# Number ramps of two VectorE comparisons moved from SBUF to PSUM in a two-layer graph network kernel

## The chip, the cores and the metric

The kernel runs on one core of a Trainium2 chip. The metric is the device time of one execution in microseconds (us); of several runs the median is given. Before the change three runs took 2354.84, 2360.38 and 2361.22 us, so the median is 2360.38 us.

## The reference

A graph of 6250 nodes with 64 features and 200000 edges goes through two layers, each added to its input. Both begin with a layer norm and a ReLU. The edges come sorted by destination.

```python
h = jnp.maximum(_layernorm(x), 0.0)
# layer 0: four basis matrices, mixed by the edge's type, weighted by the edge
msg = einsum('ebo,eb->eo', einsum('ei,bio->ebo', h[src], weight), w_comp[etype]) * edge_weight[:, None]
x = x + relu(segment_sum(msg, dst) + bias)
# layer 1: two mean aggregations over the same edges
h = jnp.maximum(_layernorm(x), 0.0)
def sage(x, W_l, b_l, W_r):
    mean = segment_sum(x[src], dst) / maximum(count(dst), 1)[:, None]
    return mean @ W_l + b_l + x @ W_r
h1 = relu(sage(h, W1_l, b1, W1_r))
x = x + sage(h1, W2_l, b2, W2_r)
```

## The kernel before

Edges are cut into tiles of 128, and four tiles make a group. There are 392 groups, in 49 steps of 8. The main loop (`aggregate(0)`, written once for each engine as a loop over the steps with the 8 groups unrolled) does two jobs side by side.

**Layer 0.** For each group, GpSimd (POOL in the profile) gathers the rows of `h[src]` from DRAM with four indirect DMAs, one per tile (`gather_group`, L576 to L584; the issue is L581). The buffer `rows` has a place for each of the 8 groups of a step, so a group's gathers wait only for TensorE to have used the same place one step earlier (`mm_done`) and for ScalarE to have written the indices (`idx_ready`, `copy_idx`, L647). VectorE makes a one-hot of each edge's node within a window of 24 nodes: `hot = (iota == rel)` (L1128), 128x96 in f32, where `iota` holds 0 to 23 in SBUF and `rel` lies in SBUF. It multiplies `hot` by the edges' four coefficients, which lie in PSUM (`weigh`, L987), and TensorE multiplies gathered rows by these weights (`products`, L1383). VectorE adds the sums of the group before into `acc` (`add_sums`, L1107).

**The adjacency matrix.** For layer 1 the kernel builds the dense count matrix of edges (sources by destinations) in windows of 8 destinations, 16 windows to a step, so two to a group. SP loads each window's edge keys. VectorE makes, in `window_hots` (L1071 to L1091), for each of a window's three sets of 128 edges (`WVIS`) a row one-hot, `row_hot = (iota_l == key)` (L1077), 128x128, and a column one-hot, `col_hot = (iota_q == key)` (L1089), 128x392. `iota_l` and `iota_q` are ramps in f16 in SBUF; the key is one number per partition, given as a scalar operand; the result is bf16 in SBUF. TensorE multiplies the two (`window`, L1366), ScalarE reads the result out of PSUM twice (L729, L732). A group has thus six L1077 and six L1089 on VectorE, in turns; a step has 48 of each. `row_hot` and `col_hot` have two places, one for each window of a group, and VectorE waits (`win_mm`) until TensorE has used a place.

**In between.** One block of 128 nodes per step is carried on to the second layer's input (`blk_layer`, `blk_norm`, `blk_split`, L1017 to L1063), which puts small VectorE instructions between those of `window_hots`; and TensorE already multiplies finished halves of the matrix (`early_sums`, L1416).

**Order on VectorE within a group** is as written (L1113 to L1168): `types_to_hot` (L969) and `blk_sums` (L1011) in a step's first group only, `window_keys` (L1002), `hot` (L1128), `window_hots` of the first window, `weigh` (L987), `window_hots` of the second window, in the last group the coefficients of the next step (L975), `add_sums` (L1107).

After the loop the dense phase multiplies the finished matrix twice (`sage_dense`, L1494) and writes the output. Before the loop VectorE turns the integer ramps that GpSimd wrote into floats (L901 to L905), copies four transposed tiles out of PSUM (L912) and tests the input (L916, L917). The lines that matter:

```python
iota_l = sb("iota_l", [P, P], f16)                       # L142
coef = ps[:, 2, ST * NB:2 * ST * NB]                     # L253, columns 128 to 255 of PSUM bank 2
dve.tensor_copy(iota_l[:, :], iota_l_i[:, :])            # L904
dve.tensor_scalar(row_hot[:, j, v, :], iota_l[:, :], keys[:, 2 * u + j, v, 1:2], None, ALU.is_equal)   # L1077
dve.tensor_tensor(hot[:, u % 2, :, :], iota_w, rel...to_broadcast([P, TPG, WIN]), ALU.is_equal)        # L1128
```

Of the kernel before, what the change touches and what calls it, by code (L numbers as in the profile page):

```python
# [6 lines left out]
def gnn_kernel(nc, x, src, dst, etype, weight_e, w_basis, w_comp, bias,  # L7
# [21 lines left out]
    f16, f8 = mybir.dt.float16, mybir.dt.float8e4  # L29
    ALU, ACT, AX = mybir.AluOpType, mybir.ActivationFunctionType, mybir.AxisListType.X  # L30

    P = 128
    N, D = x.shape
    E = src.shape[0]
    NB, NR = w_basis.shape[0], w_comp.shape[0]
    HID = w1_l.shape[1]
    EPS = 1e-5
    TPG = 4
    WIN = 24
# [18 lines left out]
    ST = U * TPG  # L58
# [33 lines left out]
    with ExitStack() as ctx:  # L92
        def sb(name, shape, dt):
            return ctx.enter_context(nc.sbuf_tensor(name, shape, dt))
# [42 lines left out]
        def in_arena_win(n, dt):  # L137
            win_used[0] += n
            return arena_win[:, win_used[0] - n:win_used[0]].bitcast(dt)

        wbase = in_arena_win(NW, f32)
        iota_l = sb("iota_l", [P, P], f16)  # L142
        iota_q = sb("iota_q", [P, WCOL], f16)
        keys = sb("keys", [P, WPS, WVIS, 2], f32)
        key_rel = sb("key_rel", [P, 2, 2, WVIS], f32)
        row_hot = in_arena_win(WVIS * P, bf16).rearrange("p (j v c) -> p j v c", j=2, v=WVIS)
# [18 lines left out]
        iota_i = sb("iota_i", [P, WIN], i32)  # L165
# [4 lines left out]
        hot = sb("hot", [P, 2, TPG, WIN], f32)  # L170
# [10 lines left out]
        iota_l_i = arena_coef[:, 3 * TALL + NW + WCOL:3 * TALL + NW + WCOL + P].bitcast(i32)  # L181
# [66 lines left out]
        ps = ctx.enter_context(nc.psum_tensor("ps", [P, 8, 512], f32))  # L248
# [2 lines left out]

        early_ps = ps[0:H3W, 7, 0:HDST]
        coef = ps[:, 2, ST * NB:2 * ST * NB].rearrange("p (t b) -> p t b", b=NB)  # L253


        s_pad = sem("s_pad")
# [535 lines left out]
        def _(dve):  # L792
# [108 lines left out]
            dve.tensor_copy(iota[:, :], iota_i[:, :])  # L901
            dve.tensor_copy(shift[:, :], shift_i[:, :])
            dve.tensor_copy(wbase[:, :], wbase_i[:, :])
            dve.tensor_copy(iota_l[:, :], iota_l_i[:, :])  # L904
            dve.tensor_copy(iota_q[:, :], iota_w_i[:, :])  # L905
            link(dve.tensor_single_scalar(rel_i[:, :], rel_i[:, :], NR - 1, ALU.bitwise_and))
            link(dve.tensor_copy(rel_of_p[:, :], rel_i[:, :]))
# [1 line left out]
            for n in range(4):  # L909
                q, w = n * 512, min(512, TALL - n * 512)  # L910
                dve.wait_ge(tr_done, n + 9)
                dve.tensor_copy(dst_rel[:, q:q + w], ps[:, (n + 8) % 6, 0:w]).then_inc(dst_copied, 1)  # L912
            dve.wait_ge(dst_copied, 4)
            def count_below(into, a, b, bound, tmp):

                link(dve.tensor_tensor(tmp, a, b, ALU.subtract))  # L916
                link(dve.tensor_scalar(tmp, tmp, bound, None, ALU.is_lt, ALU.add, accum_out=into))  # L917
# [66 lines left out]
            iota_w = iota[:, :].unsqueeze(1).to_broadcast([P, TPG, WIN])  # L984
# [32 lines left out]
            def blk_layer(n, i, j, b):  # L1017

                if n == 0:
                    dve.wait_ge(blk_mm, i + 1)  # L1020
                    dve.tensor_tensor(blk_rows[:, j, :], blk_banks[j][0][:, 0:D], bias_bc[:, :],
                                      ALU.add).then_inc(blk_step[j], 1)
                else:
                    dve.wait_ge(x_loaded[j], 16 if j else i * 16 + 16)
                    dve.wait_ge(blk_step[j], blk_done(i, j, 1))
                    dve.scalar_tensor_tensor(out=xb[:, b, :].rearrange("p a d -> p (a d)"), in0=blk_rows[:, j, :],
                                             scalar=0.0, in1=blk_x[:, j, :], op0=ALU.max, op1=ALU.add
                                             ).then_inc(blk_x_ready, 1)
# [42 lines left out]
            def window_hots(it, u, j):  # L1071


                b = bass.ds(dve.snap(blk, min_val=0, max_val=NBLK - 2), 1)
                dve.wait_ge(win_mm, it * WPS + (2 * u + j + 1))
                for v in range(WVIS):
                    dve.tensor_scalar(row_hot[:, j, v, :], iota_l[:, :], keys[:, 2 * u + j, v, 1:2], None,  # L1077
                                      ALU.is_equal)
                    if (j, v) == (0, 0):
                        dve.wait_ge(key_rel_ready, it * U + (u + 1))  # L1080
                    if (u, j) == (1, 1) and v < 2:
                        blk_layer(v, it, 0, b)
                    if (u, j, v) == (3, 1, 1):
                        blk_norm(it, 0, b)
                    if (u, j) == (6, 1):
                        blk_split(v, it, 0, b)
                    if (u, j) == (7, 0):
                        blk_split(3 + v, it, 0, b)
                    ins = dve.tensor_scalar(col_hot[:, j, v, :], iota_q[:, :], key_rel[:, u % 2, j, v:v + 1], None,  # L1089
                                            ALU.is_equal)  # L1090
                ins.then_inc(hots_ready, 1)  # L1091

            def aggregate(k):
# [16 lines left out]
                with dve.Fori(0, STEPS) as it:  # L1110
                    dve.load(regs[0:U], meta[0:1, 0, bass.ds(it * U, U)])  # L1111
                    dve.load(regs[U:2 * U], meta[0:1, 1, bass.ds(it * U, U)])  # L1112
                    for u in range(U):  # L1113
# [10 lines left out]
                        rel = dst_rel[:, bass.ds(tile0, TPG)]  # L1124
                        cf = coef[:, u * TPG:(u + 1) * TPG, :]
                        if k == 0 and u == 0:
                            dve.wait_ge(coef_done, it + 1)
                        dve.tensor_tensor(hot[:, u % 2, :, :], iota_w, rel.unsqueeze(2).to_broadcast([P, TPG, WIN]),  # L1128
                                          ALU.is_equal).then_inc(onehot_ready if k == 0 else wts_ready, 1)
                        with dve.If(extra > 0):  # L1130
                            dve.reg_mov(x_base, regs[u])
# [178 lines left out]


            aggregate(0)

            dve.wait_ge(faults_mm, 1)
# [345 lines left out]
```

## Time and profile before

| What | Value |
|---|---|
| median of three runs | 2360.38 us |
| the profiled execution, its own time | 2362.15 us |
| its span, first to last instruction | 2360.3 us |
| mean granted TensorE clock | 0.742 |
| VectorE (DVE) busy | 1586.1 us, 67% |
| GpSimd (POOL) busy | 1550.3 us, 66% |
| TensorE (PE) busy | 1661.2 us, 70% |
| ScalarE (ACT) busy | 987.7 us, 42% |

The profile is of one execution. An engine's share is over the whole span, in which a prologue (to about 86 us), the main loop (to about 2072 us) and the dense phase follow each other, so no engine's share tells what limits the loop. VectorE instructions overlap in the trace: the next one's start lies some 80 ns ahead of the end of the one before where nothing holds it, so what an instruction costs its engine is the distance from its start to the next start.

### The profile page before, as it was taken

How to read it: one execution, taken by the hardware profiler on the slowest of the kernel's cores; microseconds unless marked ns; L12 is line 12 of the kernel's file. 1: busy time of each engine (PE TensorE's matmuls, PEld its weight loads, DVE VectorE, ACT ScalarE, POOL GpSimd, SP SyncE). 2: the span in 40 equal slices, each digit the busy share in tenths (PEclk: the TensorE clock that was granted, in tenths of full speed). 3: DMA queues.
4: the chain of work that ended last, by engine and by line, in shares of the span. 5: the costliest groups of instructions: out<-in, count | busy, mean ns of one | idle time of the engine just before them, and what ended most of it. 6: DMA issues, size and time to landing. Idle time of an engine off the chain costs nothing.

```text
span 2360.3 us, 64618 instructions
## 1 busy us (share of the span) xinstructions
PE 1661.2 (70%) x16490; PEld 1112.0 (47%) x16491; DVE 1586.1 (67%) x7263; ACT 987.7 (42%) x3223; POOL 1550.3 (66%) x1599
## 2 busy tenths in 40 slices
PE   1376767676766677666676677666667767669999
PEld 1244445444444444444444444444444545446665
DVE  7678867777776767776776777777776777733100
ACT  4245544444454544444454544444444444411000
POOL 3777777777777777777777777777777777700000
PEclk7678776768676766777677766777676676769999
DMA  5332323232222323232222223232222222268284
GB/s 173 86 69 64 72 52 68 60 68 60 67 62 59 67 53 68 60 68 60 63 65 60 61 60 68 60 68 60 59 68 56 64 60 68 59 160 302 73 297 162
DMA packets 301702, 196.20 MB, mean 83 GB/s; under 512 B 183007, under 2 KB 247943, under 8 KB 301163
## 3 DMA queue, kind: packets, MB, share of 16 engines
q1 hardware_dynamic: 242679, 136.61, 20.2%
q0 software_dynamic: 50512, 52.28, 11.9%
q10 hardware_dynamic: 8244, 5.00, 0.7%
q14 instruction: 252, 2.06, 0.3%
q8 instruction: 15, 0.25, 0.0%
HBM read 145.31 MB, written 49.20 MB: 82 GB/s over the span
## 4 chain that ended last, share of the span: by engine, by line
POOL 28%; PE 28%; issue 19%; DVE 16%; DMA 4%; DVEq 4%; ACT 1%; POOLq 1%; SPq 0%; ACTq 0%
POOL rows L581 27%; PE ps L1494 9%; PE ps L1366 7%; DVE arena_win L1089 5%; PE ps L1383 4%; PE ps L1416 4%; DVE arena_win L1077 4%; DMA rows<-table,idx 3%; DVE wts L987 1%; PE ps L1504 1%; DVEq L1112 1%; DVEq L1111 1%; PE ps L1406 1%; DVE acc L1107 1%; DVE hot L1128 1%
## 5 line engine op out<-in xcount | busy, mean ns | idle before, releaser
L581 POOL DMA_INDIRECT rows<-table,idx x1568 | 1533.3, 978 | 515.2 <-issue 452.8
L1366 PE MATMUL ps<-arena_win 128*128 128x392 bf16 x2352 | 708.3, 424 | 200.8 <-DVE arena_win L1089 162.6
L729 ACT ACTIVATE edge_rows_f<-ps 128x392 fp8e4<-128x392 f32 x784 | 389.1, 496 | 1042.6 <-PE ps L1366 1037.9
L1089 DVE TENSOR_SCALAR arena_win<-iota_q,key_rel 128x392 bf16<-128x392 f16 x2352 | 786.4, 334 | 0.0
L1077 DVE TENSOR_SCALAR arena_win<-iota_l,keys 128x128 bf16<-128x128 f16 x2352 | 626.0, 266 | 221.5 <-PE ps L1366 216.8
L1383 PE MATMUL ps<-wts,rows 128*64 128x48 f32 x6272 | 351.8, 271 | 269.1 <-DMA rows<-table,idx 203.0
L1383 PEld LDWEIGHTS ps<-wts,rows 128*64 128x64 f32 x6272 | 300.8, 182 | 453.2 <-issue 366.3
L732 ACT ACTIVATE arena_win<-ps,neg_exact 128x392 bf16<-128x392 f32 x784 | 458.0, 584 | 0.0
L1366 PEld LDWEIGHTS ps<-arena_win 128*128 128x128 bf16 x2352 | 203.8, 113 | 395.5 <-ACT arena_win L732 173.3
L1416 PEld LDWEIGHTS ps<-edge_rows_f,arena_rows 128*97 128x97 bf16 x4802 | 333.5, 159 | 28.6 <-issue 11.6
L1416 PE MATMUL ps<-edge_rows_f,arena_rows 128*97 128x64 fp8e4 x4802 | 329.2, 235 | 0.0
L987 DVE TENSOR_TENSOR wts<-hot,ps 128x384 f32<-128x384 f32 x392 | 211.8, 540 | 0.0
L1356 PE MATMUL ps<-comp_parts,types_hot 128*128 128x16 bf16 x1200 | 40.2, 175 | 187.9 <-DVE types_hot L969 187.9
L732 ACT ACTIVATION_READ_ACCUMULATOR arena_win<-ps,neg_exact x784 | 160.7, 205 | 0.0
L969 DVE TENSOR_SCALAR types_hot<-types,rel_of_p 128x1024 bf16<-128x1024 int32 x50 | 39.3, 786 | 178.2 <-issue 174.7
L1356 PEld LDWEIGHTS ps<-comp_parts,types_hot 128*128 128x128 bf16 x1200 | 35.8, 104 | 222.0 <-issue 222.0
L1128 DVE TENSOR_TENSOR hot<-iota,arena_cols 128x96 f32<-128x96 f32 x392 | 96.9, 247 | 0.1
L1293 DVE TENSOR_TENSOR node_rows_a<-ps,recip_cnt 128x256 f32 (+1 forms) x13 | 5.3, 409 | 123.3 <-PE ps L1504 123.3
L749 ACT ACTIVATE acc<-ps 97x512 f32<-97x512 f32 (+1 forms) x26 | 14.9, 573 | 162.8 <-PE ps L1494 162.7
L648 ACT ACTIVATE idx<-arena_cols 128x4 int32 (+1 forms) x400 | 81.2, 205 | 0.0
L1050 DVE SCALAR_TENSOR_TENSOR xc<-ps,blk_stat,b_bc 128x32 f32 (+1 forms) x51 | 12.8, 250 | 97.9 <-PE ps L1406 97.9
L1107 DVE TENSOR_TENSOR acc<-acc,ps 128x48 f32 x393 | 75.2, 191 | 3.9 <-PE ps L1383 3.9
(177 smaller groups left out, 1112.8 us busy)
## 6 DMA issues: line engine op xcount, KB each, us to landing
a_dram<-edge_rows_f SPq DMA_DIRECT2D x101, 392.0 KB
types<-types_dram SPq DMA_DIRECT2D x204, 128.0 KB
rows<-table,idx POOLq DMA_INDIRECT x1568
keys<-keys_dram SPq DMA_DIRECT2D x784, 3.0 KB
arena_cols<-a_dram SPq DMA_DIRECT2D x4, 3136.0 KB, 10.3
acc<-a_dram SPq DMA_DIRECT2D x4, 3136.0 KB, 10.9
arena_coef<-a_dram SPq DMA_DIRECT2D x4, 3136.0 KB, 10.6
early_dram<-edge_rows_f SPq DMA_DIRECT2D x101, 28.0 KB
```

The lines of the kernel that those rows point to most:

```text
L581: pool.indirect_dma_start(rows[:, u, t, :], None, tables[k], bass.IndirectOffsetOnAxis(ap=idx[:, u, t:t + 1].bitcast(u32), axis=0),).then_ ...
L729: act.activation(a_half[:, s // HW, :, (s % HW) * WD:(s % HW + 1) * WD], win.rearrange("p (b d) -> p b d", d=WD), ACT.Copy, saturate=True)
L732: act.activation(above[:, :], win, ACT.Relu, bias=neg_exact[:, 0:1], accum_out=above_sum[:, bass.ds(it * WPS + s, 1)]).then_inc(win_read, 1)
L987: return dve.tensor_tensor(into, hots.unsqueeze(2).to_broadcast([P, TPG, NB, WIN]), cf.unsqueeze(3).to_broadcast([P, TPG, NB, WIN]), ALU.mult)
L1077: dve.tensor_scalar(row_hot[:, j, v, :], iota_l[:, :], keys[:, 2 * u + j, v, 1:2], None, ALU.is_equal)
L1089: ins = dve.tensor_scalar(col_hot[:, j, v, :], iota_q[:, :], key_rel[:, u % 2, j, v:v + 1], None, ALU.is_equal)
L1107: dve.tensor_tensor(into, into, ps[0:parts, slot, 0:nb * WIN].rearrange("p (b w) -> p b w", w=WIN), ALU.add).then_inc(psum_free, 1)
L1128: dve.tensor_tensor(hot[:, u % 2, :, :], iota_w, rel.unsqueeze(2).to_broadcast([P, TPG, WIN]), ALU.is_equal).then_inc(onehot_ready if k == ...
L1366: ins = pe.matmul(ps[:, 3 + j, 0:WCOL], row_hot[:, j, v, :], col_hot[:, j, v, :], start=v == 0, stop=v == WVIS - 1)
L1383: ins = pe.matmul(ps[half * D:(half + 1) * D, slot, 0:2 * WIN], rows[:, u, t, :], weights[:, t, 2 * half:2 * half + 2, :].rearrange("p b w ...
L1416: ins = pe.matmul(early_ps, parts1[:, b, :], a_half[:, h, b, :], start=b == 0, stop=b == NBLK - 1)
L1494: ins = pe.matmul(ps[0:H3W, bank, 0:halves * HDST], parts[:, b, :], a_buf[buf][:, 0:halves, b * HDST:(b + 1) * HDST], start=q == 0, stop=q ...
```

## The change

The ramp of the row comparisons, `iota_l`, is no longer an f16 tensor in SBUF but 128 f32 columns of PSUM bank 2, behind `coef`. A second copy of the 24-number ramp, `iota_near`, lies next to it and is read by the node one-hot of the main loop. (`iota` in SBUF stays for the other uses; the fallback aggregations with k of 1 and 2 keep it.) Both are written by VectorE before the loop, after the four copies out of PSUM that bank 2 served until then.

```diff
-        iota_l = sb("iota_l", [P, P], f16)
...
         coef = ps[:, 2, ST * NB:2 * ST * NB].rearrange("p (t b) -> p t b", b=NB)
+        iota_near = ps[:, 2, 2 * ST * NB + P:2 * ST * NB + P + WIN]
+        iota_l = ps[:, 2, 2 * ST * NB:2 * ST * NB + P]
...
             dve.tensor_copy(wbase[:, :], wbase_i[:, :])
-            dve.tensor_copy(iota_l[:, :], iota_l_i[:, :])
             dve.tensor_copy(iota_q[:, :], iota_w_i[:, :])
...
             dve.wait_ge(dst_copied, 4)
+            dve.tensor_copy(iota_l, iota_l_i[:, :])
+            dve.tensor_copy(iota_near, iota_i[:, :])
...
                 for v in range(WVIS):
-                    dve.tensor_scalar(row_hot[:, j, v, :], iota_l[:, :], keys[:, 2 * u + j, v, 1:2], None,
+                    dve.tensor_scalar(row_hot[:, j, v, :], iota_l, keys[:, 2 * u + j, v, 1:2], None,
                                       ALU.is_equal)
...
-                        dve.tensor_tensor(hot[:, u % 2, :, :], iota_w, rel.unsqueeze(2).to_broadcast([P, TPG, WIN]),
+                        near = iota_near.unsqueeze(1).to_broadcast([P, TPG, WIN]) if k == 0 else iota_w
+                        dve.tensor_tensor(hot[:, u % 2, :, :], near, rel.unsqueeze(2).to_broadcast([P, TPG, WIN]),
                                           ALU.is_equal).then_inc(onehot_ready if k == 0 else wts_ready, 1)
```

The only instructions that change places are the casts on VectorE in the prologue. Before (a row is the line, the operation, what it writes and reads, and the output's shape):

```order
L903 CAST arena_win<-arena_coef 128x784
L904 CAST iota_l<-arena_coef 128x128
L905 CAST iota_q<-arena_coef 128x392
L906 TENSOR_SCALAR rel_i<-rel_i 128x1
L907 CAST rel_of_p<-rel_i 128x1
L912 COPY arena_cols<-ps 128x512 x3
L912 COPY arena_cols<-ps 128x128
L916 TENSOR_TENSOR arena_coef<-edge_rows_f 128x1651
```

And with the change, whose line numbers are shifted by one to three:

```order
L904 CAST arena_win<-arena_coef 128x784
L905 CAST iota_q<-arena_coef 128x392
L906 TENSOR_SCALAR rel_i<-rel_i 128x1
L907 CAST rel_of_p<-rel_i 128x1
L912 COPY arena_cols<-ps 128x512 x3
L912 COPY arena_cols<-ps 128x128
L914 CAST ps<-arena_coef 128x128
L915 CAST ps<-iota_i 128x24
L918 TENSOR_TENSOR arena_coef<-edge_rows_f 128x1651
```

The cast of `iota_l` has moved behind the copies out of PSUM, and one cast of 24 columns is new. In the loop the same instructions stand in the same order on every engine, with other operands in two of VectorE's.

## Rows read from the trace of the kernel before

**Rows 1.** The page: costliest groups; busy, mean ns of one, idle before.
```profile
L581 POOL DMA_INDIRECT rows<-table,idx x1568 | 1533.3, 978 | 515.2 <-issue 452.8
...
L1077 DVE TENSOR_SCALAR arena_win<-iota_l,keys 128x128 bf16<-128x128 f16 x2352 | 626.0, 266 | 221.5 <-PE ps L1366 216.8
```

**Rows 2.** One line's instructions, L581: ns min/median/max, first and last start; idle before, until.
```profile
L581 POOL DMA_INDIRECT rows<-table,idx x1568: 941/948/2179, 47.8 to 2067.8; - x196
...
  issue: 452.8, 1485
```

**Rows 3.** Waits of TensorE, 400 to 2000 us: total us, times, longest.
```profile
PE ps L1383 <- DMA rows<-table,idx: 170.2, 121, 3.1
```

**Rows 4.** Timeline, prologue: start us, us, engine, line.
```profile
53.16 1.88 DVE L916 TENSOR_TENSOR arena_coef<-edge_rows_f 128x1651 f32<-128x1651 f32 x1
...
54.33 1.52 POOL L581 DMA_INDIRECT rows<-table,idx  x1 [0.30 <-issue]
...
71.18 0.35 DVE L948 TENSOR_SCALAR_CACHE_REDUCE arena_coef<-arena_rows,thr 112x128 f32<-112x128 f32 x1 [5.82 <-DMA arena_rows<-keys_dram,tile_cnt_i]
```

**Rows 5.** Timeline, a gather begun beside L1128, and the next one beside L987.
```profile
569.14 0.24 DVE L1128 TENSOR_TENSOR hot<-iota,arena_cols 128x96 f32<-128x96 f32 x1
569.14 1.20 POOL L581 DMA_INDIRECT rows<-table,idx  x1 [0.30 <-issue]
...
569.31 0.24 DVE L1077 TENSOR_SCALAR arena_win<-iota_l,keys 128x128 bf16<-128x128 f16 x1
569.48 0.31 DVE L1089 TENSOR_SCALAR arena_win<-iota_q,key_rel 128x392 bf16<-128x392 f16 x1
569.71 0.24 DVE L1077 TENSOR_SCALAR arena_win<-iota_l,keys 128x128 bf16<-128x128 f16 x1
...
570.49 0.54 DVE L987 TENSOR_TENSOR wts<-hot,ps 128x384 f32<-128x384 f32 x1
570.64 0.96 POOL L581 DMA_INDIRECT rows<-table,idx  x1 [0.30 <-issue]
```

**Rows 6.** Timeline: a gather begun beside L1089, and one beside L1077.
```profile
2011.18 0.31 DVE L1089 TENSOR_SCALAR arena_win<-iota_q,key_rel 128x392 bf16<-128x392 f16 x1
2011.18 1.12 POOL L581 DMA_INDIRECT rows<-table,idx  x1 [0.30 <-issue]
...
322.22 0.26 DVE L1077 TENSOR_SCALAR arena_win<-iota_l,keys 128x128 bf16<-128x128 f16 x1
...
322.26 1.01 POOL L581 DMA_INDIRECT rows<-table,idx  x1 [0.30 <-issue]
```

**Rows 7.** VectorE instructions that read PSUM, and L1077: ns min/median/max; shapes.
```profile
L1077 DVE TENSOR_SCALAR arena_win<-iota_l,keys x2352: 234/243/484, 92.0 to 2069.5; 128x128 bf16<-128x128 f16 x196
...
L1052 DVE TENSOR_SCALAR edge_rows_f<-ps,blk_stat x51: 240/241/244, 117.2 to 2082.8; 128x32 f32<-128x32 f32 x51
...
L912 DVE COPY arena_cols<-ps x4: 281/681/692, 51.0 to 52.8; 128x512 f32<-128x512 f32 x3, 128x128 f32<-128x128 f32 x1
...
L1128 DVE TENSOR_TENSOR hot<-iota,arena_cols x392: 239/245/285, 91.7 to 2065.5; 128x96 f32<-128x96 f32 x196
...
L1021 DVE TENSOR_TENSOR edge_rows_f<-ps,bias_bc x51: 211/225/227, 97.6 to 2077.8; 128x64 f32<-128x64 f32 x51
```

**Rows 8.** Timeline: first instruction of step 0 and of step 48 on VectorE.
```profile
85.91 0.82 DVE L969 TENSOR_SCALAR types_hot<-types,rel_of_p 128x1024 bf16<-128x1024 int32 x1 [3.30 <-DMA types<-types_dram]
...
2031.82 0.75 DVE L969 TENSOR_SCALAR types_hot<-types,rel_of_p 128x1024 bf16<-128x1024 int32 x1 [3.60 <-issue]
```

**Rows 9.** Busy time by stretch, steps 1 to 4 (126.9 to 270.7 us) together, us.
```profile
sum 143.80, PE 103.09 PEld 69.45 DVE 119.41 ACT 76.69 POOL 109.66; mean PE 25.77 PEld 17.36 DVE 29.85 ACT 19.17 POOL 27.41
```

**Rows 10.** Waits of VectorE and TensorE in steps 1 to 4: total us, times, longest.
```profile
DVE types_hot L969 <- issue: 18.8, 5, 4.1
...
DVE arena_win L1077 <- PE ps L1366: 6.4, 8, 1.2
...
PE ps L1383 <- DMA rows<-table,idx: 0.8, 1, 0.8
```

## The prediction

> **What bounds the kernel now.** I read the costliest groups first, then one line of them by itself, then the waits of the engine behind it, then single pairs of rows in the timeline. The groups [rows 1] show 1568 gathers on GpSimd, 978 ns each, with 452.8 us of idle time ahead of them that nothing released. The view of that line [rows 2] puts that idle time at 1485 pieces, so 305 ns each: it is the gap from one gather to the next, always there. A gather thus costs 978 + 305 = 1283 ns, and 32 of them 41.1 us. VectorE's first instructions of step 0 and step 48 [rows 8] lie 1945.9 us apart, which is 40.5 us a step. So the loop runs at the pace of GpSimd issuing gathers. TensorE says the same: between 400 and 2000 us it waits 170.2 us, 4.4 us a step, for gathered rows to land [rows 3].
>
> VectorE is close behind. It begins its loop 38 us after the first gather [rows 2, 8], and while it catches up TensorE waits only 0.8 us for rows in four steps [rows 10]. Those four steps take 143.8 us [rows 9], 36.0 us each: 29.9 us of VectorE busy, 4.7 us before L969 at the step's start (18.8 us over the four), 1.6 us waiting for TensorE before L1077 (6.4 us), and small rest [rows 9, 10]. That is the step of everything but GpSimd, and VectorE sets it. The slack against 40.5 us is 4.5 us a step.
>
> **Why a gather takes 978 ns and not 941.** Its shortest is 941 ns and its median 948 [rows 2]. Over the median the gathers lose 1533.3 - 1568 x 0.948 = 46.8 us in all. The timeline shows to what. In the prologue VectorE runs L916, two f32 inputs in SBUF, from 53.16 us, the next instruction starting at about 55.0; a gather begun at 54.33 takes 1.52 us [rows 4], some 0.6 us over, as if it waited to about that end. In the loop a gather begun together with L1128, again two inputs in SBUF, takes 1.20 us; the one begun 0.15 us into L987, which has one input in SBUF and one in PSUM, takes 0.96 [rows 5]. One begun with an L1089 takes 1.12, one begun 0.04 us into an L1077 takes 1.01 [rows 6]. So each gather needs, some 50 ns after its start, something that VectorE holds while it runs one of these, but not while it runs L987. I sorted all 1568 gathers by the VectorE instruction in progress 47 ns after their start: 90 had L1128, and are together 8.1 us over 947 ns; 301 had L1077, 3.4 us over; 533 had L1089, 29 us over; the rest make up the remaining 8 us or so. Rows 5 and 6 show one of each.
>
> The Trainium skill, "SBUF — State Buffer", section "Who interferes with whom", says that VectorE and GpSimd share a pair of SBUF ports, that a VectorE copy or compare in a two-port mode keeps GpSimd out for the whole instruction, that one with two SBUF inputs keeps out GpSimd's reads, and that one with at most one SBUF input outside those modes does neither. The rows agree: L916 and L1128 lengthen a gather, L987 doesn't.
>
> **The change, part by part.**
>
> *L1128 and L1077 no longer read a tensor from SBUF beside their other operands.* L1128 then has the operands of L987, one tensor in PSUM and one in SBUF, and its 8.1 us go. L1077 has its one tensor input in PSUM, and its 3.4 us go. That is 11.5 us on the path. The bounds: nothing, if L1089 is met instead by the gathers that are set free; and 30 us, if what L1089 holds also shrinks, because a gather kept waiting behind L1128 is kept by the L1077 right after it too (1.20 us is 0.25 over, while L1128 ends its turn after 0.17 [rows 5]). I take 12: L1089 keeps its number and its length, 48 a step of 0.23 us each (569.48 to 569.71 [rows 5]), 11 us of 40.5 or 27%, where now 34% of the gathers meet it, so it should rather give back a little than take.
>
> *L1077 gets longer.* Before, 266 ns in the mean, 243 in the median, 234 at the least [rows 1, 7]. The nearest row of the same kind is L1052, a compare-like operation from PSUM in f32 with a scalar per partition: 241 ns for 32 columns [rows 7]. L912, also from PSUM in f32, gives the price of a column: (681 - 281) / 384 = 1.04 ns. For 128 columns that makes 241 + 96 x 1.04 = 341 ns, 75 more than the mean now; 48 a step are 3.6 us of VectorE. The lower bound is L912's 281 ns for 128 columns [rows 7], 15 ns more, 0.7 us a step. The upper bound takes 341 against the 234 of an L1077 that nothing held up: if GpSimd's holding of VectorE (266 - 234 ns) merely moves on to the next L1089, the growth is 107 ns, 5.1 us a step. I take 75, since L1052 is the same operation from the same place. VectorE's own step becomes 36.0 + 3.6 = 39.6 us, less up to 1.6 us that it now waits for TensorE in front of L1077 [rows 10], so 38 to 39.6. GpSimd's becomes 41.1 - 12/49 = 40.8. **It still sets the pace**, and the added VectorE time lies in the 4.4 us that TensorE now waits for rows. If that cover were gone, every microsecond of a step would cost 49. What is late next is VectorE, 1.2 us or more behind.
>
> The Trainium skill, "VectorE: DVE Perf Modes", sections "Why PSUM operands drop a tier" and "The TRN2 errata", speaks against the change: an f32 operand in PSUM takes the slowest mode, and its table (58 + columns/4 cycles from SBUF, 120 + columns from PSUM, at 0.96 GHz) would estimate 94 ns before, 258 after, 165 more. The rows share the direction, but L1077 from SBUF already takes its engine 170 ns (569.31 to 569.48 [rows 5]), not 94.
>
> *L1128's own length*: L1021, with its first operand in PSUM, takes 225 ns for 64 columns, so 258 for 96, against 245 now [rows 7]; 8 a step are 0.1 us more. Nothing.
>
> *The casts before the loop*: one moved behind the copies and one new, about 0.2 us each, in front of L916. VectorE waits 5.82 us further on for a DMA [rows 4], which hides them.
>
> *The rest.* No DMA, semaphore or wait is added. Behind the loop the dense phase is untouched.
>
> **The sum.** 11.5 and a little, so -12 us, on the profiled execution's 2362.15: 2350. That execution lay 1.8 us above the median of 2360.4, so I predict 2348 for the median.
>
> **Rivals.**
>
> *VectorE becomes the bound (slower).* The place is the stretch of L1077 and L1089 in each group; it decides from a growth of (40.8 - 36.0) / 48 = 100 ns per L1077 on, if none is absorbed by its waits for TensorE. At the upper bound of 107 ns a step is 41.1 us, the loop ends at 85.9 + 49 x 41.1 = 2100 in place of 85.9 + 49 x 40.5 = 2072, and the time is 2388. For it speaks that VectorE is dense in the free steps; against it that L1052 gives 75 and that 1.6 us of waits lie ready to take some. Chance 0.13.
>
> *A compare from PSUM grows by twice that.* Were the growth 165 ns, the step would be 36.0 + 7.9 = 43.9 us, the loop would end at 2237, and the time would be about 2525. This is what the table on the Trainium skill's page makes of it. Against it stand L1052 and the 170 ns of today's L1077; chance 0.02.
>
> *L1089 takes over.* The gathers fall into a fixed pattern against VectorE's instructions, since L1089 itself waits for GpSimd; a longer L1077 shifts that pattern, and more gathers may begin beside an L1089. It has 29 of the 46.8 us now, and a third more would eat the gain: 2354 to 2367, the likeliest about 2360. The same time comes out if L1077 from PSUM holds GpSimd as before, so that the change doesn't do what it seems to. Chance 0.22.
>
> *The relief is larger*, because L1077 and L1089 no longer hold GpSimd one right after the other: 30 us off, 2330. Chance 0.06.
>
> **How the numbers follow.** The forecast, 7 to 23 us off (2337 to 2353), has 0.57. A change under 0.3% (7 us) can't be told from none here. Faster by more than that: 0.57 + 0.06 = 0.63. The same: 0.22. Slower: 0.13 + 0.02 = 0.15. The range from 2334 to 2367 takes in the forecast and the case without gain, and leaves out the slower cases and most of the larger relief.
>
> **What would show it right or wrong.** Right: the gathers' mean falls from 978 to about 970 ns, with the minimum still near 941; gathers begun beside the node one-hot take about 0.95 us; the row compare reads 335 to 350 ns with hardly any spread; TensorE still waits for gathered rows, some 1 to 3 us a step; VectorE stays behind GpSimd for some 15 to 20 steps in place of 5 before it has caught up. Wrong: gathers as long as before with more of them beside the column compare; or gaps between gathers above 305 ns and no waits of TensorE for rows, which would mean that VectorE now sets the step; or a row compare well above 350 ns.

## The result, and the profile after

The changed kernel takes 2329.31 us (four runs, 2325.47 to 2332.34). Four runs of the kernel before on the same chip have a median of 2357.73 us. The ratio is 0.988 [0.986, 0.990]. It is faster, as forecast, but by 28 us where 12 were forecast, and the time lies below the predicted range. The profiled executions are 2362.15 us before and 2332.34 after, 29.8 apart.

The costliest groups of the page after answer to [rows 1]:

```profile
L582 POOL DMA_INDIRECT rows<-table,idx x1568 | 1500.3, 957 | 514.8 <-issue 457.2
L1079 DVE TENSOR_SCALAR arena_win<-ps,keys 128x128 bf16<-128x128 f32 x2352 | 797.6, 339 | 59.0 <-PE ps L1369 54.2
L1091 DVE TENSOR_SCALAR arena_win<-iota_q,key_rel 128x392 bf16<-128x392 f16 x2352 | 774.0, 329 | 0.0
L971 DVE TENSOR_SCALAR types_hot<-types,rel_of_p 128x1024 bf16<-128x1024 int32 x50 | 41.1, 821 | 162.9 <-issue 159.1
```

The line of the gathers by itself, ns min/median/max, answers to [rows 2]:

```profile
L582 POOL DMA_INDIRECT rows<-table,idx x1568: 940/944/2454, 47.6 to 2034.4; - x196
```

The row compare (L1077, now L1079) reads 339 ns in place of 266. The gathers' sum falls from 1533.3 to 1500.3 us, that is 33.0, and the last gather starts 33.4 us earlier (2034.4 against 2067.8 [rows 2]). So the whole gain is made in the loop. Behind the last gather some of it is given back. The busy time of that stretch (us, then PE, PEld, DVE, ACT, POOL, granted clock, DMA), of the kernel before and of the one after:

```profile
2068.70:2360.30 291.60, 269.00 (x1501) 177.89 (x1499) 59.16 (x220) 27.96 (x62) 0.02 (x1) 0.93 0.60 201
```

```profile
2035.30:2330.40 295.10, 272.98 (x1501) 180.49 (x1501) 60.11 (x223) 27.25 (x61) 0.03 (x1) 0.92 0.60 198
```

TensorE runs the same 1501 instructions 4 us longer at a granted clock of 0.92 in place of 0.93, and the stretch is 3.5 us longer. 33.4 - 3.5 is the 29.9 us by which the spans differ.

VectorE in steps 1 to 4 after, by stretch and by wait, answers to [rows 9, 10], and TensorE's wait between 400 and 2000 us to [rows 3]:

```profile
sum 153.40, PE 106.81 PEld 70.16 DVE 135.34 ACT 77.13 POOL 116.22; mean PE 26.70 PEld 17.54 DVE 33.84 ACT 19.28 POOL 29.06
```

```profile
DVE types_hot L971 <- issue: 13.5, 4, 3.7
DVE arena_win L1079 <- PE ps L1369: 1.1, 2, 0.8
...
PE ps L1386 <- DMA rows<-table,idx: 125.3, 110, 2.9
```

VectorE is busy 33.84 us a step in place of 29.85, and its own step is 153.4 / 4 = 38.4 us. TensorE still waits 125.3 us for rows, 3.1 us a step. So GpSimd still sets the pace.

**By class.** I sorted the 1568 gathers of both kernels as the prediction did, by the VectorE instruction in progress 47 ns after the start, and summed what each is over 947 ns. (An instruction counts as in progress until 75 ns before its row ends, since the next one starts about there.)

| VectorE instruction met | before: gathers, us over | after: gathers, us over |
|---|---|---|
| node one-hot (L1128, L1131) | 90, 8.1 | 87, -0.2 |
| row compare (L1077, L1079) | 301, 3.4 | 478, -1.6 |
| column compare (L1089, L1091) | 533, 29.1 | 408, 4.9 |
| types compare (L969, L971) | 21, 0.9 | 41, 6.8 |
| none or another | 623, 6.7 | 554, 5.5 |
| all | 1568, 48.4 | 1568, 15.4 |

Two gathers of after, one begun beside the node one-hot and one beside the types compare (timeline: start, us):

```profile
664.34 0.95 POOL L582 DMA_INDIRECT rows<-table,idx  x1 [0.31 <-issue]
664.35 0.26 DVE L1131 TENSOR_TENSOR hot<-ps,arena_cols 128x96 f32<-128x96 f32 x1
...
913.19 0.75 DVE L971 TENSOR_SCALAR types_hot<-types,rel_of_p 128x1024 bf16<-128x1024 int32 x1 [3.28 <-issue]
913.31 1.45 POOL L582 DMA_INDIRECT rows<-table,idx  x1 [0.30 <-issue]
```

Beside the two instructions whose ramps the change moves to PSUM no gather loses time any more: 13.4 us. The types compare takes 5.9 back. But the largest part, 24.2 us, comes from the column compare, which the change doesn't touch. That is what the experiments are about.

### The profile page after: what moved, and what is told of

Same layout as the page of the kernel before. It is cut to its first block, busy times and chain, and to the rows that moved or that the text cites. A ratio compares the mean times of both kernels' runs of the same rounds, so it can differ in the third digit from the quotient of the medians.

```text
span 2330.4 us, 64619 instructions
## 1 busy us (share of the span) xinstructions
PE 1646.7 (71%) x16490; PEld 1094.2 (47%) x16491; DVE 1781.2 (76%) x7264; ACT 994.8 (43%) x3223; POOL 1517.4 (65%) x1599
## 4 chain that ended last, share of the span: by engine, by line
POOL 39%; PE 23%; issue 19%; DVE 10%; DMA 5%; DVEq 2%; ACT 1%; POOLq 1%; SPq 0%; ACTq 0%
POOL rows L582 39%; PE ps L1497 9%; PE ps L1369 5%; DMA rows<-table,idx 4%; DVE arena_win L1091 3%; PE ps L1386 3%; DVE arena_win L1079 3%; PE ps L1419 3%; PE ps L1507 1%; ACT arena_win L733 1%; PE ps L1530 1%; DVE wts L989 1%; PE ps L1510 0%; POOLq L580 0%; DVEq L1114 0%
## 5 line engine op out<-in xcount | busy, mean ns | idle before, releaser
L582 POOL DMA_INDIRECT rows<-table,idx x1568 | 1500.3, 957 | 514.8 <-issue 457.2
L1369 PE MATMUL ps<-arena_win 128*128 128x392 bf16 x2352 | 699.6, 420 | 309.4 <-DVE arena_win L1091 264.0
L1079 DVE TENSOR_SCALAR arena_win<-ps,keys 128x128 bf16<-128x128 f32 x2352 | 797.6, 339 | 59.0 <-PE ps L1369 54.2
L1091 DVE TENSOR_SCALAR arena_win<-iota_q,key_rel 128x392 bf16<-128x392 f16 x2352 | 774.0, 329 | 0.0
L1386 PE MATMUL ps<-wts,rows 128*64 128x48 f32 x6272 | 339.6, 265 | 147.8 <-DMA rows<-table,idx 133.0
L1386 PEld LDWEIGHTS ps<-wts,rows 128*64 128x64 f32 x6272 | 288.2, 176 | 329.5 <-issue 300.1
L1369 PEld LDWEIGHTS ps<-arena_win 128*128 128x128 bf16 x2352 | 198.5, 112 | 509.3 <-issue 237.8
L971 DVE TENSOR_SCALAR types_hot<-types,rel_of_p 128x1024 bf16<-128x1024 int32 x50 | 41.1, 821 | 162.9 <-issue 159.1
L1131 DVE TENSOR_TENSOR hot<-ps,arena_cols 128x96 f32<-128x96 f32 x392 | 96.7, 247 | 0.1
L1004 DVE TENSOR_TENSOR key_rel<-keys,arena_win 128x6 f32<-128x6 f32 x392 | 60.6, 155 | 8.5 <-DMA keys<-keys_dram 5.0
```

Source lines behind the costliest of these rows:

```text
L582: pool.indirect_dma_start(rows[:, u, t, :], None, tables[k], bass.IndirectOffsetOnAxis(ap=idx[:, u, t:t + 1].bitcast(u32), axis=0),).then_ ...
L1079: dve.tensor_scalar(row_hot[:, j, v, :], iota_l, keys[:, 2 * u + j, v, 1:2], None, ALU.is_equal)
L1131: dve.tensor_tensor(hot[:, u % 2, :, :], near, rel.unsqueeze(2).to_broadcast([P, TPG, WIN]), ALU.is_equal).then_inc(onehot_ready if k == 0 ...
L1369: ins = pe.matmul(ps[:, 3 + j, 0:WCOL], row_hot[:, j, v, :], col_hot[:, j, v, :], start=v == 0, stop=v == WVIS - 1)
L1386: ins = pe.matmul(ps[half * D:(half + 1) * D, slot, 0:2 * WIN], rows[:, u, t, :], weights[:, t, 2 * half:2 * half + 2, :].rearrange("p b w ...
```

## The experiments

**Theory A, the rhythm.** GpSimd also holds VectorE up, in the second half of a gather. Where it lets go, VectorE starts again in step with the gathers, and where the next column compare then stands when the next gather needs the ports depends on how far one column compare lies behind another. The longer row compare moved it to a place where it does no harm. **Theory B, no double hold.** A row compare in PSUM holds nothing, so a gather is never kept by a row and a column compare one right after the other. **Theory C, the format.** It is the f32 operand. With theory B any row compare from PSUM gives the gain, with A any longer distance does.

### The two halves alone

`rows_only` moves `iota_l` and leaves L1131 with `iota` in SBUF. `hot_only` moves only the other ramp:

```diff
-                        dve.tensor_tensor(hot[:, u % 2, :, :], iota_w, rel.unsqueeze(2).to_broadcast([P, TPG, WIN]),
+                        near = iota_near.unsqueeze(1).to_broadcast([P, TPG, WIN]) if k == 0 else iota_w
+                        dve.tensor_tensor(hot[:, u % 2, :, :], near, rel.unsqueeze(2).to_broadcast([P, TPG, WIN]),
```

> Only the ramp of the row compare lies in PSUM; the node one-hot reads its ramp from SBUF again. Theory A (rhythm): the column compare, which still holds GpSimd, is released when a gather's own hold ends, and the longer row compare behind it (0.26 us in place of 0.16) puts the next column compare some 60 to 70 ns ahead of the next gather's read, so that the read comes before the hold takes effect; this stays. Theory B (no double hold): with the row compare out of the way VectorE never holds GpSimd twice in a row, and a gather that meets a column compare loses less; this stays too. Both: gathers 960 to 962 ns in the mean (957 with the whole change, 978 before), because the node one-hot costs its 4 to 8 us again; about 2333 to 2338 us where the whole change has 2329.

> Only the ramp of the node one-hot lies in PSUM; the row compare is as before the change. Both theories: gathers beside the node one-hot no longer wait (8 us), the column compares' 29 us stay or shift by a few; gathers 972 to 974 ns in the mean; about 2348 to 2352 us against 2358 before.

The gathers of `rows_only`, then of `hot_only`:

```profile
L581 POOL DMA_INDIRECT rows<-table,idx x1568 | 1502.4, 958 | 514.7 <-issue 456.5
```

```profile
L582 POOL DMA_INDIRECT rows<-table,idx x1568 | 1530.8, 976 | 514.9 <-issue 448.1
```

`rows_only` is the whole gain: 2331.78 us, ratio 0.987 [0.985, 0.989], and its column compares lose the gathers 5.4 us. Beside its node one-hot, which still reads two tensors from SBUF, 90 gathers lost 0.3 us, where 90 lost 8.1 before: 82 of them began 100 ns or more into it, when little of it was left, while before 29 that began at most 30 ns into it lost 6.6 of the 8.1. So with the row ramp moved, the rhythm does what moving the node ramp was to do. `hot_only` gives 2357.16 us, 0.998 [0.997, 0.999], less than was expected. The gathers beside its node one-hot are free (-0.2 us over), as theory has it, but the column compare now meets 584 gathers and costs 33.0 us in place of 29.1. So half of what was set free ran into the next holder.

### The same place, but short

`psum_f16` keeps the row ramp in PSUM, but as f16, which makes the compare short again (against the changed kernel):

```diff
-        iota_l = ps[:, 2, 2 * ST * NB:2 * ST * NB + P]
+        iota_l = ps[:, 2, 2 * ST * NB:2 * ST * NB + P // 2].bitcast(f16)
...
-            dve.tensor_copy(iota_l, iota_l_i[:, :])
+            dve.tensor_copy(iota_l.bitcast(f32), iota_l16[:, :].bitcast(f32))
```

> The whole change, but the row compare's ramp lies in PSUM as f16 instead of f32, so that the compare should take about 274 ns in place of 339 (0.19 us to the next start in place of 0.26). Nothing of it is in SBUF beside its scalar. Theory A (rhythm): the next column compare now starts about 125 ns ahead of the gather's read, its hold is in effect and 110 ns of it remain; gathers 966 to 972 ns in the mean, 15 to 24 us lost again, 2344 to 2353 us, though VectorE has 3 us less to do in each step. Theory B (no double hold): gathers as with f32, 957 ns or less, 2325 to 2331 us.

```profile
L583 POOL DMA_INDIRECT rows<-table,idx x1568 | 1525.3, 973 | 514.9 <-issue 448.0
...
L1081 DVE TENSOR_SCALAR arena_win<-ps,keys 128x128 bf16<-128x128 f16 x2352 | 640.7, 272 | 190.6 <-PE ps L1371 186.6
```

The compare reads 272 ns, and of the gain a quarter to a third is left: 2354.61 us, 0.996 [0.995, 0.998], gathers 973 ns (8.0 us less in the sum, where the change has 33.0), 28.8 us lost to column compares. That is a little more loss than theory A expected. The 274 gathers that met a row compare lost 0.2 us in all, so it holds nothing, and theory B, which asked for 957 ns, falls.

### Longer again, in f16

`f16_w192` and `f16_w256` are `psum_f16` with a wider row compare. The columns behind 128 compare with zeros and nobody reads them:

```diff
+        RW = 192
...
-        iota_l = ps[:, 2, 2 * ST * NB:2 * ST * NB + P // 2].bitcast(f16)
+        iota_l = ps[:, 2, 2 * ST * NB:2 * ST * NB + RW // 2].bitcast(f16)
...
-                    ins = pe.matmul(ps[:, 3 + j, 0:WCOL], row_hot[:, j, v, :], col_hot[:, j, v, :],
+                    ins = pe.matmul(ps[:, 3 + j, 0:WCOL], row_hot[:, j, v, 0:P], col_hot[:, j, v, :],
```

> As psum_f16, but ramp and row one-hot are 192 columns wide, of which TensorE uses the first 128: the row compare should take about 33 ns more, 305 ns in place of 272, 0.23 us to the next start. Theory A (rhythm): between psum_f16 (gathers 973 ns) and the changed kernel (957): 959 to 968 ns, 2332 to 2346 us. Theory C (what counts is the 2-byte format, by whatever way, and not the length): gathers 970 to 975 ns as in psum_f16, 2350 to 2357 us.

> As psum_f16, 256 columns wide: about 339 ns, the length of the changed kernel's row compare, from 2-byte data and with twice the columns. Theory A (rhythm): the length alone decides, so gathers 955 to 960 ns and few of them beside a column compare lose anything; 2326 to 2335 us. Theory C (the format): 970 to 975 ns, 2350 to 2357 us.

The gathers and the row compare, with 192 and then with 256 columns:

```profile
L584 POOL DMA_INDIRECT rows<-table,idx x1568 | 1497.4, 955 | 515.2 <-issue 447.5
L1083 DVE TENSOR_SCALAR arena_win<-ps,keys 128x192 bf16<-128x192 f16 x2352 | 716.8, 305 | 115.2 <-PE ps L1373 108.0
```

```profile
L584 POOL DMA_INDIRECT rows<-table,idx x1568 | 1500.2, 957 | 514.9 <-issue 457.3
L1083 DVE TENSOR_SCALAR arena_win<-ps,keys 128x256 bf16<-128x256 f16 x2352 | 794.9, 338 | 51.3 <-PE ps L1373 46.3
```

With 256 columns the compare is as long as the f32 one (338 against 339 ns), and everything comes back: 2329.3 us, 0.987 [0.985, 0.989]. Theory C falls: the length is what matters. With 192 columns, 305 ns, it is already all there, 2326.83 us, 0.986 [0.985, 0.988], which is more than expected. So for a compare from PSUM the bound lies between 272 and 305 ns.

### The pause lengthened, no ramp moved

Three kernels leave the kernel before as it is, ramps in SBUF, and put a dead instruction behind each row compare. `pad64` and `pad152` write zeros (64 in f32, 152 in bf16); `pad_psum` reads four columns of PSUM:

```diff
+                    dve.memset(pad[:, j, v, :], 0.0)
```

```diff
+                    dve.tensor_scalar(pad[:, j, v, :], pad_in, 1.0, None, ALU.max)
```

> The kernel before, both ramps in SBUF, with one memset of 64 columns of an unused buffer behind each row compare; only the distance from one column compare to the next changes, by about 0.085 us, and what holds GpSimd stays. Theory A (rhythm): the distance is about that of the changed kernel, so the gathers that meet a column compare stop losing; gathers 958 to 966 ns in the mean, in spite of the node one-hot's 8 us; 2335 to 2348 us if VectorE's step (about 40 us) still fits under GpSimd's. Theory B (no double hold): the row compare still holds GpSimd right before or after the column compare; gathers 975 ns or more, 2358 to 2370 us.

> The kernel before with a memset of 152 columns (2 bytes each) behind each row compare; the 64 columns of pad64 lengthened the distance between two column compares by only 12 ns (394 to 406), so 152 should give about 100 ns, 0.49 to 0.50 us, that of the changed kernel, with both ramps in SBUF and both compares holding GpSimd. Theory A (rhythm): the gathers beside a column compare lose under 12 us in all (29 before), gathers 958 to 965 ns; VectorE's own step rises to 39.5 to 41 us and may set the pace, so 2335 to 2360 us. Rival (the row compare must not hold GpSimd): gathers 968 ns or more.

> The kernel before, both ramps in SBUF and both compares holding GpSimd, with one VectorE instruction behind each row compare that takes four columns from PSUM to an unused buffer; it can't run beside the next one as a memset does (pad64 and pad152 both left the distance at 405 ns), and should lengthen the distance between two column compares from 394 to some 470 ns, between f16_w192 (457) and the changed kernel (490). Theory A (rhythm): gathers beside a column compare lose under 8 us (29 before), gathers 955 to 964 ns, though the row compare holds GpSimd as before; VectorE's own step is then about 40 us, so 2333 to 2350 us. Rival (the row compare must not hold GpSimd): gathers 966 ns or more.

The three in this order:

```profile
L582 POOL DMA_INDIRECT rows<-table,idx x1568 | 1519.3, 969 | 514.7 <-issue 451.3
...
L1080 DVE MEMSET pad<- 128x64 f32 x2352 | 263.4, 112 | 0.0
```

```profile
L582 POOL DMA_INDIRECT rows<-table,idx x1568 | 1515.5, 966 | 515.0 <-issue 452.4
...
L1080 DVE MEMSET pad<- 128x76 uint32 x2352 | 286.9, 122 | 0.0
```

```profile
L583 POOL DMA_INDIRECT rows<-table,idx x1568 | 1506.4, 961 | 515.1 <-issue 456.9
...
L1082 DVE TENSOR_SCALAR pad<-ps 128x4 f32<-128x4 f32 x2352 | 388.2, 165 | 0.0
```

The two memsets don't do what they were meant to do. They ran almost wholly beside the compares: the distance from one column compare to the next rose from 394 ns (median) to 405 only, not by the length of the memset, and the 152 bf16 zeros went out as 76 words. The times, 2350.3 us, 0.995 [0.993, 0.996], and 2346.19 us, 0.995 [0.993, 0.997], decide nothing. `pad_psum` did make the distance longer, to about 463 ns. It is **2333.78 us, 0.988 [0.987, 0.990]**: nearly the whole gain with both ramps still in SBUF and two instructions a pair where there was one. The gathers lose 3.3 us to the column compares, although every holder of the kernel before is still there; the node one-hot still costs 4.2. So no ramp need be moved for the gain, only the distance, as theory A has it. (That the added instruction stands between the two compares would suit theory B as well; B fell with `psum_f16`.)

### What holds, taken away

`types4` is the changed kernel with the types compare cut in four, since it meets more gathers than before:

```diff
-                dve.tensor_scalar(types_hot[:, :], types[:, :], rel_of_p[:, 0:1], None,
-                                  ALU.is_equal).then_inc(types_hot_ready, 1)
+                for q in range(4):
+                    cols = slice(q * U * SUB // 4, (q + 1) * U * SUB // 4)
+                    ins = dve.tensor_scalar(types_hot[:, cols], types[:, cols], rel_of_p[:, 0:1], None,
+                                            ALU.is_equal)
+                ins.then_inc(types_hot_ready, 1)
```

`types4_w192` is `f16_w192` with the same edit. `no_hold` is `psum_f16` with that edit and the column ramp in PSUM too, in f16, so that the row compare, the column compare and the node one-hot all read their ramps from PSUM:

```diff
-        iota_q = sb("iota_q", [P, WCOL], f16)
+        iota_q = ps[:, 2, 2 * ST * NB + WIN:2 * ST * NB + WIN + WCOL // 2].bitcast(f16)
```

> The changed kernel with the compare at a step's start, 128x1024 in one instruction, cut in four of 256 columns. In the changed kernel 41 gathers begun beside it lose 6.8 us, up to 0.7 us each. If each of the four holds GpSimd only for its own quarter, these lose under 2.5 us: gathers about 954 ns, 2323 to 2327 us. Rival: the 0.4 us more at each step's start shift the rhythm of the compares behind it, or a gather kept by one quarter is kept by the next as well: 957 ns or more, 2328 to 2335 us.

> The four-piece types compare of types4 together with the 192 columns of f16 in PSUM of f16_w192 (gathers beside a column compare lost 1.8 us there, 5 in the changed kernel). If the two gains add, gathers about 949 to 950 ns, 2315 to 2318 us; if the pieces shift the rhythm of the compares, 951 to 955 ns, 2319 to 2326 us.

> Both ramps in PSUM as f16 (128 and 392 columns), types compare in four: neither compare reads a tensor from SBUF, so nothing in the pairs holds GpSimd and no rhythm matters. Gathers 945 to 948 ns. The column compare should take 102 ns more (410 ns), the row compare 272, so two column compares lie about 0.53 us apart, VectorE's own step is 39.5 to 40 us and GpSimd's 40.0: 2314 to 2325 us. If VectorE is the later one, gathers stay short but gaps before them grow, 2325 to 2340 us.

In this order:

```profile
L582 POOL DMA_INDIRECT rows<-table,idx x1568 | 1491.7, 951 | 514.9 <-issue 447.4
...
L973 DVE TENSOR_SCALAR types_hot<-types,rel_of_p 128x256 bf16<-128x256 int32 x200 | 63.1, 376 | 166.2 <-issue 162.9
```

```profile
L584 POOL DMA_INDIRECT rows<-table,idx x1568 | 1494.1, 953 | 516.0 <-issue 452.0
```

```profile
L584 POOL DMA_INDIRECT rows<-table,idx x1568 | 1483.9, 946 | 517.8 <-issue 448.8
L1098 DVE TENSOR_SCALAR arena_win<-ps,key_rel 128x392 bf16<-128x392 f16 x2352 | 959.7, 408 | 0.0
```

`types4` takes the 6.8 us of the types compare down to 1.2 and gives 2319.48 us, 0.983 [0.981, 0.985]. With 192 columns it is no better, 2321.3 us, 0.983 [0.982, 0.985]: the two gains don't add up, since beside the column compares, where `f16_w192` lost 1.8 us, 5.6 are lost again. That is how a gain by rhythm goes when another length changes. `no_hold` is the fastest, **2317.52 us, 0.981 [0.980, 0.983]**. Of its gathers, 621 met a column compare, more than in any other kernel here, and lost nothing (-2.2 us over 947 ns). None of its 2352 column compares reads more than 422 ns, where 407 is the median, so they aren't held up either. With column compares of 408 ns VectorE is busy 1817.8 us, against 1586.1 before, and gathers of 946 ns still follow one another at 307 ns. Its lead over `types4` is 2 us, within the two intervals; both beat the kernel before and the changed kernel.

### The rhythm in the rows

Four timelines show a pair of gathers each, or the second of a pair: the kernel before, the kernel after, `psum_f16` and `pad_psum`.

```profile
1635.58 0.95 POOL L581 DMA_INDIRECT rows<-table,idx  x1 [0.30 <-issue]
...
1636.24 0.40 DVE L1089 TENSOR_SCALAR arena_win<-iota_q,key_rel 128x392 bf16<-128x392 f16 x1
...
1636.57 0.23 DVE L1077 TENSOR_SCALAR arena_win<-iota_l,keys 128x128 bf16<-128x128 f16 x1
1636.73 0.31 DVE L1089 TENSOR_SCALAR arena_win<-iota_q,key_rel 128x392 bf16<-128x392 f16 x1
1636.84 1.02 POOL L581 DMA_INDIRECT rows<-table,idx  x1 [0.30 <-issue]
```

```profile
262.84 0.94 POOL L582 DMA_INDIRECT rows<-table,idx  x1 [0.30 <-issue]
...
263.44 0.43 DVE L1091 TENSOR_SCALAR arena_win<-iota_q,key_rel 128x392 bf16<-128x392 f16 x1
263.79 0.33 DVE L1079 TENSOR_SCALAR arena_win<-ps,keys 128x128 bf16<-128x128 f32 x1
264.05 0.34 DVE L1091 TENSOR_SCALAR arena_win<-iota_q,key_rel 128x392 bf16<-128x392 f16 x1
264.09 0.94 POOL L582 DMA_INDIRECT rows<-table,idx  x1 [0.30 <-issue]
```

```profile
433.77 0.47 DVE L1093 TENSOR_SCALAR arena_win<-iota_q,key_rel 128x392 bf16<-128x392 f16 x1
434.16 0.27 DVE L1081 TENSOR_SCALAR arena_win<-ps,keys 128x128 bf16<-128x128 f16 x1
434.35 0.31 DVE L1093 TENSOR_SCALAR arena_win<-iota_q,key_rel 128x392 bf16<-128x392 f16 x1
434.46 1.01 POOL L583 DMA_INDIRECT rows<-table,idx  x1 [0.30 <-issue]
```

```profile
272.20 0.42 DVE L1093 TENSOR_SCALAR arena_win<-iota_q,key_rel 128x392 bf16<-128x392 f16 x1
272.54 0.23 DVE L1080 TENSOR_SCALAR arena_win<-iota_l,keys 128x128 bf16<-128x128 f16 x1
272.70 0.15 DVE L1082 TENSOR_SCALAR pad<-ps 128x4 f32<-128x4 f32 x1
272.77 0.36 DVE L1093 TENSOR_SCALAR arena_win<-iota_q,key_rel 128x392 bf16<-128x392 f16 x1
272.84 0.94 POOL L583 DMA_INDIRECT rows<-table,idx  x1 [0.30 <-issue]
```

In each the first column compare reads 0.40 to 0.47 us in place of 0.31: it was held up in the gather's second half. In the whole trace of before, column compares begun 500 to 750 ns after a gather's start read 386 to 489 ns (medians of pieces of 50 ns), and those begun earlier or later 309 to 324. The row compare behind it starts 0.30 us ahead of the next gather in the last three (263.79 and 264.09, 434.16 and 434.46, 272.54 and 272.84), and 0.27 in the first. In the whole trace of after, 114 column compares of 0.38 us or more have a row compare right behind them, and in 113 cases it starts 290 to 309 ns before the next gather; in `psum_f16` 150 of 160, in the kernel before 179 of 282 (102 others 260 to 269).

From there the distance from a row compare to the column compare behind it counts: 0.16, 0.26, 0.19 and 0.23 us here. It leaves the next column compare 0.11, 0.04, 0.11 and 0.07 us ahead of the gather, and the gather takes 1.02, 0.94, 1.01 and 0.94. In numbers, the largest class of column compares that began in the 120 ns ahead of a gather:

| kernel | column compare begun ahead of the gather | gathers | lost over 947 ns |
|---|---|---|---|
| before | 101 to 120 ns | 144 | 11.2 us |
| `psum_f16` | 101 to 120 ns | 298 | 19.4 us |
| `f16_w192` | 61 to 80 ns | 236 | 0.4 us |
| `pad_psum` | 61 to 80 ns | 136 | 1.2 us |
| after | 41 to 60 ns | 171 | -0.2 us |

In these classes a column compare begun 101 to 120 ns ahead of a gather costs it some 70 ns, and one begun 41 to 80 ns ahead next to nothing, though both are in progress when the gather needs the ports. The later ones wait themselves: they read 370 ns in the median in `f16_w192` and 336 in after, where the 298 of `psum_f16` read 306 (in the rows above, 0.36 and 0.34 us against 0.31). So their hold had not begun when the gather's did. Where this turns is not a fixed distance. Of the column compares begun 41 to 80 ns ahead, the gather waited for 4 of 174 in after and for 21 of 283 in `f16_w192`, but for 51 of 77 in `psum_f16`, which cost 6.2 us; in each of these cases exactly one of the two waited. What decides there is open. That fewer gathers meet a column compare explains little: 533 met one before, 408 after and 529 in `f16_w192`, and they lost 29.1, 4.9 and 1.8 us.

The Trainium skill, "SBUF — State Buffer", section "Who interferes with whom", says that whichever of the two engines issues first gets the shared ports for the whole instruction, and that the other one waits. The rows agree that one waits for the other. The 171 gathers of the last row of the table speak against the order, if the issue is where a row begins: the compare began first, and they lost nothing. The section also says that an instruction with at most one SBUF input, outside the two-port modes, doesn't contend. `no_hold` is in line with that: 621 gathers beside a column compare, nothing lost.

**Still open**: why the types compare meets 41 gathers after, 21 before; and why the gathers of `pad64` and `pad152` are 9 and 12 ns shorter at a distance of only 405 ns. In these two a column compare read 0.25 and 0.24 us in the median, in place of 0.31, and in `pad64` 132 gathers that one began 21 to 40 ns ahead of lost 8.4 us, where 35 of after lost 0.1. So the place that counts seems to be tied to when the compare works, not to when its row begins; no run was made on that. Nor was a row compare made longer than 339 ns, so whether the loss comes back at a greater length is not shown.

## Why the prediction was right or wrong

- *L1128 and L1077 stop holding up gathers, 11.5 us.* Right in size: -0.2 and -1.6 us over are left, so 13.4 are gone. The reason is only half of it. In `hot_only` it works by itself, and the gathers beside the node one-hot are free, but the column compares take half of that back. In `rows_only`, where the node one-hot still holds, its loss is 0.3 us all the same, by the rhythm.
- *L1077 grows to 341 ns, from L1052's 241 and the column price of L912.* Right: 339, which is 73 more, between the bounds of 15 and 107.
- *VectorE's own step is 38 to 39.6 us, and GpSimd still sets the pace.* Right: 38.4, and TensorE waits 3.1 us a step for rows, where 1 to 3 were forecast. VectorE's waits for TensorE before the row compare fell from 6.4 us in four steps [rows 10] to 1.1, as was allowed for. It caught up after 11 steps, not 15 to 20.
- *The casts, L1128's own length.* Nothing, as said: L1131 reads 247 ns, and 247 before.
- **"L1089 keeps its number and its length, ... so it should rather give back a little than take."** This is the step that failed. What holds a gather was read rightly, but the term for L1089 was put at 0 or a small loss, by a reason that doesn't hold: the prediction counted which share of VectorE's time belongs to L1089, as if gathers began at random against it. It measured 24.2 us of gain. The two engines aren't at random to each other: L1089 is held by one gather and restarts in step with the next, and the longer L1077 moves where it stands; `pad_psum` has the gain with no ramp moved. The trace of before had signs of it: gathers met L1089 in 34% of the cases with 27% of the time, and the L1077 of a mean of 266 ns against a least of 234 shows VectorE being held. The prediction even said in the rival *L1089 takes over* that the gathers fall into a fixed pattern that a longer L1077 shifts, and took it for a loss alone. `psum_f16` shows the case without the shift, 2354.61 us.
- *The relief is larger, 2330 us, chance 0.06.* This came out in time, 2329, but not by the reason given, that L1077 and L1089 no longer hold GpSimd one behind the other: in `psum_f16`, of the two only L1089 holds, and the ratio is 0.996 in place of 0.988. The time was met by luck.
- *Not foreseen*: the types compare, 5.9 us more, and the stretch behind the loop, 3.5 us longer.
- *The rivals with VectorE as the bound* were refuted by L1079 alone. The table of the Trainium skill, "VectorE: DVE Perf Modes", section "The TRN2 errata", gives an estimate of 165 ns more; the rows show 73.

With the measured terms the sum is 13.4 us beside L1128 and L1077, 24.2 beside L1089, -5.9 for the types compare and 1.2 for the rest, 33.0 in all before rounding, less 3.5 behind the loop: 29.5 of the 29.8 us between the two profiled executions.

## What to carry to other kernels

Where two engines exclude each other and each runs a regular pattern, as here, the loss can be set by their phase: a longer instruction on the engine that isn't the bound made this kernel faster, and a count by shares of time told nothing about it. So look at where in the other engine's period an instruction starts again after it was held, and try two or three lengths. A gain of that sort can go with the next change of any length, as part of it did in `types4_w192`. Taking the hold itself away gave more, with a long holder cut in pieces (`types4`) or the operands of the holders in PSUM (`no_hold`), and in `no_hold` it no longer hangs on the phase.

## What was not expected of the hardware

- A column compare does not hold up a gather from its row's start on. Begun 61 to 80 ns ahead in `f16_w192`, 236 gathers lost 0.4 us and the compares waited; begun 101 to 120 ns ahead in `psum_f16`, 298 gathers lost 19.4 us.
- A compare from PSUM is shorter in f16 than in f32: 272 ns for 128 columns against 339, and 338 for 256. The Trainium skill, "VectorE: DVE Perf Modes", section "Why PSUM operands drop a tier", lets an operand in PSUM run at the doubled rate unless it is f32; these rows agree: twice the columns in f16 take as long as the f32 compare, to 1 ns.
- A memset between two compares cost next to nothing: 112 ns by its row, 11 ns by the distance between the column compares around it.
- The types compare in four pieces keeps VectorE busy for 63.1 us in place of 41.1, and the kernel is 10 us faster for it (2319.48 against 2329.31 us, ratios 0.983 and 0.988).
